# Attention epilogues spread anew over ScalarE and VectorE, and the combT transposes moved into the expert loop

**Profile.** One profiled execution on the slowest core, in us unless ns is written; L12 is line 12 of the kernel. 1 busy time (PEld: TensorE's weight loads), 2 busy tenths in 40 slices (PEclk: granted clock), 3 DMA queues, 4 the chain that ended last, 5 costly groups with the idle time before them and its releaser, 6 DMA issues.

```text
span 6150.6 us, 65986 instructions; the slowest of 8 cores (6129.4 to 6150.6 us)
## 1 busy us (share of the span) xinstructions
PE 5031.7 (82%) x24644; PEld 2342.4 (38%) x24644; DVE 1309.0 (21%) x3089; ACT 1620.8 (26%) x4195; POOL 190.0 (3%) x333
## 2 busy tenths in 40 slices
PE   3444444447999899989989998999899989998999
PEld 1222222223444344444434443444344434443444
DVE  1222222322112211221121112111211121112111
ACT  1444444432121211222122122121211222122121
POOL 0000000000000000000000000000000000000000
PEclk9666666668999899999989998999899989998999
DMA  8777777012334333423432423334333332432333
GB/s 167 178 181 178 188 186 178 25 54 115 153 130 162 124 144 151 166 113 122 160 147 113 167 116 147 151 132 160 124 147 148 134 147 115 167 131 109 151 132 127
DMA packets 101255, 867.31 MB, mean 141 GB/s; under 512 B 9552, under 2 KB 9552, under 8 KB 65360
## 3 DMA queue, kind: packets, MB, share of 16 engines
q0 software_dynamic: 76048, 787.00, 37.6%
q1 hardware_dynamic: 24896, 76.09, 3.6%
HBM read 837.91 MB, written 103.02 MB: 153 GB/s over the span
## 4 chain that ended last, share of the span: by engine, by line
PE 71%; ACT 3%; DVE 1%; issue 1%; DMA 1%; ACTq 0%; DVEq 0%; SPq 0%
PE psf L1040 24%; PE psf L983 22%; PE psf L987 22%; PE psf L846 2%; ACT silu_sb L999 1%; ACT xln_bf L161 1%; PE psb L765 1%; DMA x_sb<-x 1%; DVE h_sb L1009 1%; ACT ucp_sb L1000 1%; DVE combT L775 0%; DVE xln2T L779 0%; ACT L151 0%; ACT sqdump L132 0%; ACT sqdump L135 0%
## 5 line engine op out<-in xcount | busy, mean ns | idle before, releaser
L1040 PE MATMUL psf<-wring,h_sb 128*128 128x512 bf16 x6336 | 1464.7, 395 | 153.1 <-DVE h_sb L1009 153.1
L983 PE MATMUL psf<-xln2T,wring 128*128 128x512 bf16 x6336 | 1510.2, 381 | 0.2
L987 PE MATMUL psf<-xln2T,wring 128*128 128x512 bf16 x6336 | 1503.6, 380 | 0.0
L999 ACT ACTIVATE silu_sb<-psf 128x512 bf16<-128x512 f32 x792 | 472.8, 597 | 3288.4 <-PE psf L987 3288.3
L1040 PEld LDWEIGHTS psf<-wring,h_sb 128*128 128x128 bf16 x6336 | 635.9, 101 | 981.9 <-issue 301.6
L987 PEld LDWEIGHTS psf<-xln2T,wring 128*128 128x128 bf16 x6336 | 622.2, 98 | 755.1 <-issue 13.6
L983 PEld LDWEIGHTS psf<-xln2T,wring 128*128 128x128 bf16 x6336 | 621.9, 98 | 754.0 <-issue 13.4
L1009 DVE TENSOR_TENSOR h_sb<-silu_sb,ucp_sb 128x512 bf16<-128x512 bf16 x792 | 336.8, 425 | 2429.6 <-ACT ucp_sb L1000 2429.6
L1056 DVE SCALAR_TENSOR_TENSOR x_sb<-psf,c_sb,x_sb 128x512 f32<-128x512 f32 x576 | 432.7, 751 | 1119.9 <-PE psf L1040 1119.9
L1000 ACT CAST ucp_sb<-psf 128x512 bf16<-128x512 f32 x792 | 460.8, 582 | 0.0
L476 PE MATMUL psf<-v_sb,am 128*128 128x64 bf16 x512 | 47.8, 233 | 312.0 <-DVE am L523 251.5
(11 more groups left out here) (100 smaller groups left out, 2028.8 us busy)
## 6 DMA issues: line engine op xcount, KB each, us to landing
wring<-wbf POOLq DMA_DIRECT2D x216, 2816.0 KB, 10.3
wbf<-stg POOLq DMA_DIRECT2D x36, 1408.0 KB, 5.9
x_sb<-x SPq DMA_DIRECT2D x64, 512.0 KB, 6.5
stg<-wg POOLq DMA_DIRECT2D x16, 1408.0 KB, 11.2
stg<-wu POOLq DMA_DIRECT2D x16, 1408.0 KB, 10.6
out<-x_sb SPq DMA_DIRECT2D x32, 512.0 KB, 13.6
wbf<-stg POOLq DMA_DIRECT2D x9, 1536.0 KB, 6.1
stg<-wd POOLq DMA_DIRECT2D x8, 1536.0 KB, 12.1
```

The costliest lines, as they stand in the source:

```text
L983: t.matmul(gb, wring[:, wg0 + dt * IFF + it * C:wg0 + dt * IFF + (it + 1) * C], xln2T[:, dt * SC:(dt + 1) * SC], start=(dt == 0), stop=(dt ...
L987: ins = t.matmul(ub, wring[:, wu0 + dt * IFF + it * C:wu0 + dt * IFF + (it + 1) * C], xln2T[:, dt * SC:(dt + 1) * SC], start=(dt == 0), st ...
L999: sc.activation(silu_sb[:, (it % 2) * SC:(it % 2 + 1) * SC], gb, AF.Silu)
L1040: ins = t.matmul(db, h_sb[:, hb + it * SC + tloc * C:hb + it * SC + (tloc + 1) * C], wring[:, wd0 + it * D + dc * 512:wd0 + it * D + (dc + ...
```

**Starting point.**

| what | before |
|---|---|
| median of 3 runs | 6148.69 us (6147.02 to 6259.43) |
| profiled execution, its own time | 6152.19 us |
| span of the slowest core in it | 6150.6 us |
| PE busy | 5031.7 us (82%) |
| ACT busy | 1620.8 us (26%) |
| DVE busy | 1309.0 us (21%) |
| 250 to 1500 us: PE, ACT, DVE busy; granted clock | 614.48, 545.51, 360.14 us; 0.65 |
| 1600 to 6150 us: PE, ACT, DVE busy; granted clock | 4242.77, 970.96, 882.03 us; 0.96 |

**Reference program.**

```python
x = x + attn(layernorm(x))      # Q,K,V per head (16 heads of 64)
   # scores = einsum('bhle,bhme->bhlm', Q, K) * Dm / 8 ; out = scores @ V
   # Dm[l,m] = g_h**(l-m) for l >= m, else 0
   # c = (out - mean) / sqrt(var + eps), mean and var over (64, 4096) of a head
   # combined = c * gn_weight + gn_bias ; return combined @ Wout
x = x + ffn(layernorm(x))
   # top-2 of 8 experts by softmax, normed; every expert computed for all tokens
   # eo = (silu(x @ wg_e) * (x @ wu_e)) @ wd_e ; plus sigmoid(gate) * shared expert
```

**Change tried.** In the attention steps the masking of the scores reads PSUM directly on VectorE, in place of a ScalarE copy to `asb` that VectorE then reads; and the combination of the inner and the cross product is made on VectorE alone, by one copy and four fused multiply-adds per step, in place of four ScalarE multiplies and one VectorE add. In the second stage the transposes of the next tile's attention output, with their evictions into `combT`, are emitted one eighth at a time behind experts 1 to 8 of the current tile; the first tile keeps the old place.

```diff
-                    sc.copy(asb[:, ar0:ar0 + 4 * C], a_bank)
                     for hi, h in enumerate(heads):
                         ins = sc.mul(ku_sb[...], psb[...], gcols[:, NH + h:NH + h + 1])
...
+                def v_1(v, ..., tgt=pea_p1[m], ...):
+                    v.wait_ge(S("pea").h, tgt)
...
+                    ins = v.tensor_tensor(amr[:, :], a_bank,
+                                          dmask[:, hg * 4 * C:(hg * 4 + 4) * C], ALU.mult)
-                def v_1(v, ..., tgt=scku_m[m], ...):
-                    v.wait_ge(S("scku").h, tgt)
...
-                    ins = v.tensor_tensor(amr[:, :], asb[:, ar0:ar0 + 4 * C],
-                                          dmask[:, hg * 4 * C:(hg * 4 + 4) * C], ALU.mult)
...
-                def s_oc(sc, ...):
-                    sc.wait_ge(S("pea").h, tgt)
-                    sc.drain()
-                    for hi, h in enumerate(heads):
-                        ins = sc.mul(t1g[:, t0 + hi * HE:t0 + (hi + 1) * HE],
-                                     oio[:, 256 + hi * HE:256 + (hi + 1) * HE],
-                                     gcols[:, h:h + 1])
-                    ins.then_inc(S("scoc").h, 1)
...
                 def v_2(v, ...):
                     v.wait_ge(S("pea").h, tgt)
-                    v.wait_ge(S("scoc").h, octgt)
-                    v.tensor_add(comb_sb[:, ccx * D + hg * 4 * HE:ccx * D + (hg + 1) * 4 * HE],
-                                 t1g[:, t0:t0 + 4 * HE], oio[:, 0:4 * HE])
+                    v.tensor_copy(oicp[:, oir0:oir0 + 4 * HE], oio[:, 0:4 * HE])
+                    v.drain()
+                    for hi, h in enumerate(heads):
+                        v.scalar_tensor_tensor(
+                            comb_sb[:, ccx * D + h * HE:ccx * D + (h + 1) * HE],
+                            oio[:, 256 + hi * HE:256 + (hi + 1) * HE],
+                            gcols[:, h:h + 1],
+                            oicp[:, oir0 + hi * HE:oir0 + (hi + 1) * HE],
+                            ALU.mult, ALU.add)
                     for hi, h in enumerate(heads):
                         ins = v.scalar_tensor_tensor(tf32[tr, tc], tf32[tr, tc], gC_imm[h], ...)
...
+        def emit_combT_group(dt, src_t, dst, scale_cols, shift_cols, ld_tgt):
+            reg = psb2[:, (dt % 2) * 1024:(dt % 2) * 1024 + 512]
+            def ttr(t, ...):      # TensorE
+                if dt == 0:
+                    t.wait_ge(S("sld").h, ld_tgt)
+                if banktgt >= 1:
+                    t.wait_ge(vc.h, banktgt)
+                for tt in range(4):
+                    ins = t.transpose(reg[:, tt * C:(tt + 1) * C],
+                                      src_t[:, tt * D + dt * C:tt * D + (dt + 1) * C],
+                                      eye[:, :])
...
+            def tev(v, ...):      # VectorE
+                v.wait_ge(pe.h, tgt)
+                ins = v.tensor_scalar(dst[:, dt * SC:(dt + 1) * SC], reg[:, :],
+                                      scale_cols[:, dt:dt + 1], shift_cols[:, dt:dt + 1],
+                                      ALU.mult, ALU.add)
...
-            emit_t512b(combt_sb, combT, s12[:, 0:8], s12[:, 8:16])
-            combT_done = S("vct").n
-            pet_tr_done = S("pet").n
+            if t_i == 0:
+                emit_t512b(combt_sb, combT, s12[:, 0:8], s12[:, 8:16])
+                combT_done = S("vct").n
+                pet_tr_done = S("pet").n
+            else:
+                combT_done = pipe_state["combT_done"]
+                pet_tr_done = pipe_state["pet_tr_done"]
...
             for e in range(NEXP):
...
+                if t_i + 1 < NTILE and e >= 1:
+                    gdt = e - 1
+                    petn, vctn = emit_combT_group(gdt, combt_sb, combT,
+                                                  s12[:, 0:8], s12[:, 8:16],
+                                                  pipe_state["ldc_tgt"])
```

More of the change, by code:

```diff
@@ L115, in build_nc @@
                  "gcv0", "gcv1", "gcs0", "gcs1", "sstA", "sstB",
-                 "scku", "sctb", "scq", "scoc"):
+                 "scku", "sctb", "scq"):
         sems[name] = Sem(nc, es, name)
@@ L309, in build_nc @@
         am2 = sb1("am2", [C, 2 * 4 * C], BF16)
-        asb = sb1("asb", [C, 2 * 4 * C], BF16)
-        t1g = sb1("t1g", [C, 2 * 4 * HE], F32)
         S("sld").n += 64
@@ L417, in build_nc @@
             scku_m = {}
-            scoc_m = {}
             sctb_m = att_state.setdefault("sctb_m", {})
@@ L466, in t_p2 @@
                          kur0=kur0, vtgt=vca_v1[m], kutgt=scku_m[m],
-                         octgt=scoc_m.get(m - 2, 0),
                          tbtgt=sctb_m.get(ab_iter[0] + m - 4, 0)):
@@ L470, in t_p2 @@
                     t.wait_ge(S("scku").h, kutgt)
-                    if octgt:
-                        t.wait_ge(S("scoc").h, octgt)
                     if tbtgt:
@@ L502, in emit_v1, with v_1, s_ku @@
                 kur0 = p * 4 * HE
-                def s_ku(sc, heads=heads, a_bank=a_bank, ktr0=ktr0, kur0=kur0,
-                         ar0=(m % 2) * 4 * C, tgt=pea_p1[m]):
+                def v_1(v, hg=hg, heads=heads, a_bank=a_bank, amr=amr,
+                        tgt=pea_p1[m], stgt=(spill_tgt_prev if m == 0 else 0)):
+                    v.wait_ge(S("pea").h, tgt)
+                    if stgt:
+                        v.wait_ge(S("sst").h, stgt)
+                    ins = v.tensor_tensor(amr[:, :], a_bank,
+                                          dmask[:, hg * 4 * C:(hg * 4 + 4) * C], ALU.mult)
+                    ins.then_inc(S("vca").h, 1)
+                S("vca").n += 1
+                vca_v1[m] = S("vca").n
+                em("vector", v_1)
+                def s_ku(sc, heads=heads, ktr0=ktr0, kur0=kur0, tgt=pea_p1[m]):
                     sc.wait_ge(S("pea").h, tgt)
                     sc.drain()
-                    sc.copy(asb[:, ar0:ar0 + 4 * C], a_bank)
                     for hi, h in enumerate(heads):
@@ L516, in emit_v1 @@
                 em("scalar", s_ku)
-                def v_1(v, hg=hg, amr=amr, ar0=(m % 2) * 4 * C,
-                        tgt=scku_m[m], stgt=(spill_tgt_prev if m == 0 else 0)):
-                    v.wait_ge(S("scku").h, tgt)
-                    if stgt:
-                        v.wait_ge(S("sst").h, stgt)
-                    ins = v.tensor_tensor(amr[:, :], asb[:, ar0:ar0 + 4 * C],
-                                          dmask[:, hg * 4 * C:(hg * 4 + 4) * C], ALU.mult)
[L525 to L528, removed]
             def emit_v2(m):
@@ L535, in emit_v2, with v_2 @@
                 u_bank = bank(4 if p == 0 else 1)
-                def s_oc(sc, heads=heads, oio=oio_bank, t0=(m % 2) * 4 * HE,
-                         tgt=pea_p2[m]):
-                    sc.wait_ge(S("pea").h, tgt)
-                    sc.drain()
-                    for hi, h in enumerate(heads):
-                        ins = sc.mul(t1g[:, t0 + hi * HE:t0 + (hi + 1) * HE],
-                                     oio[:, 256 + hi * HE:256 + (hi + 1) * HE],
-                                     gcols[:, h:h + 1])
-                    ins.then_inc(S("scoc").h, 1)
[L546 to L552, removed]
-                    v.wait_ge(S("scoc").h, octgt)
-                    v.tensor_add(comb_sb[:, ccx * D + hg * 4 * HE:ccx * D + (hg + 1) * 4 * HE],
-                                 t1g[:, t0:t0 + 4 * HE], oio[:, 0:4 * HE])
+                def v_2(v, ccx=ccx, heads=heads, oio=oio_bank, ub=u_bank,
+                        oir0=(m % 2) * 4 * HE, tgt=pea_p2[m]):
+                    v.wait_ge(S("pea").h, tgt)
+                    v.tensor_copy(oicp[:, oir0:oir0 + 4 * HE], oio[:, 0:4 * HE])
+                    v.drain()
+                    for hi, h in enumerate(heads):
+                        v.scalar_tensor_tensor(
[4 more added lines that the diff above has]
+                            ALU.mult, ALU.add)
                     for hi, h in enumerate(heads):
@@ L754, in build_nc, with ttr, tev @@
         next_piece = 3
+        def emit_combT_group(dt, src_t, dst, scale_cols, shift_cols, ld_tgt):
+            pe, vc = S("pet"), S("vct")
+            reg = psb2[:, (dt % 2) * 1024:(dt % 2) * 1024 + 512]
+            def ttr(t, dt=dt, reg=reg, banktgt=vc.n - 1, ld_tgt=ld_tgt):
+                if dt == 0:
[6 more added lines that the diff above has]
+                                      eye[:, :])
+                ins.then_inc(pe.h, 1)
+            pe.n += 1
+            em("tensor", ttr)
+            def tev(v, dt=dt, reg=reg, tgt=pe.n):
+                v.wait_ge(pe.h, tgt)
+                ins = v.tensor_scalar(dst[:, dt * SC:(dt + 1) * SC], reg[:, :],
+                                      scale_cols[:, dt:dt + 1], shift_cols[:, dt:dt + 1],
+                                      ALU.mult, ALU.add)
+                ins.then_inc(vc.h, 1)
+            vc.n += 1
+            em("vector", tev)
+            return pe.n, vc.n
         def emit_t512b(src_t, dst, scale_cols=None, shift_cols=None):
```

(7 more changed lines are left out.)

**Forecast.** Attention was taken to be bound by ScalarE's in-order queue, with VectorE the limit afterwards. 6149 less 224 (attention) less 15 (tile boundaries) is 5910 us; it predicted 5908 us, range 5865 to 5965.

**Effect.** Faster: a run takes 4.0% less time than it did.

The kernel after takes 5911.37 us (median of 9 runs, lowest 5898.76), against 6154.14 us for the kernel before in 10 runs. The ratio is 0.9598, with a 95% interval of 0.9586 to 0.9611: about 247 us less, and 243 us between the two medians.

What follows compares the result with a forecast made beforehand.

Steps and rivals of the forecast that it cites:

- ScalarE's in-order queue bounds attention: Attention before the change: ScalarE works through all of each 4.35 us step but 1.17 us waiting for VectorE's state update.
- VectorE becomes the limit, 2.6 us per step: Attention after: mask 0.69, copy 0.36, multiply-adds 0.60, state updates 0.60, drain and waits 0.35 us; ScalarE keeps 1.6 us.
- just about: Attention after: the cross-engine loop spans two steps and some 5 us, so it was said to fit just about.
- The 224 us forecast for 128 steps: Attention's gain: 4.35 less 2.6 is 1.75 us per step, over 128 steps 224 us.
- The loop closing in each step, about 4.5 us: Rival in attention: engine loop closes every step, attention gains nothing, about 6130 us; a result within 2% got 0.05.
- GpSimd's conversion doesn't cap this, 60 us to spare: Stage 1: weight conversion had ended 286.9 us before the stage did, so some 60 us stay spare after the gain.
- Net about 2 us per tile boundary, 15 us: Stage 2, 7 boundaries: 5.9 us wait becomes about 1.7, less seven transpose groups at some 0.3 us each.
- What the forecast held for only possible: Tile boundaries: up to as much again as the 15 us if TensorE starts Wout at a higher clock.

**Why the prediction was right.**

It forecast 5908 us (5865 to 5965); 5911.37 came out. The direction and the mechanism in attention were right. Two sizes were off, against each other.

**The main cause: the chain between ScalarE and VectorE in attention no longer closes within each step.** A step took 4.35 us before (4.27 on average) and 2.55 us on average after, and the 8 chunks of 16 steps became 216 us shorter; with the attention part alone the kernel took 5950 us, 200 us less than before. Before, VectorE could mask the scores only when ScalarE had copied them and scaled K (it waited 2.40 us in each step), ScalarE's queue stood behind a `tbf` copy that waited 1.17 us for VectorE's state update, and that update stood behind ScalarE's four multiplies (0.58 us of wait). Either link is enough. With the score copy put back alone a step took 4.62 us and the kernel 6131 to 6148 us; with the four multiplies put back alone 3.89 us and 6060 us. In the first of these ScalarE had 2.2 us of work in 4.62. So it wasn't ScalarE's load that held the kernel, but the order in which two in-order queues waited for each other. Without both links the chain runs over two steps, 5.11 us long, and two such chains overlap.

**"ScalarE's in-order queue bounds attention": right in the word "in-order", too loose as a sum of work.** A step of 4.35 us held 3.1 us of ScalarE work (0.48 + 0.93 + 0.93 + 0.76). A reader who takes away the 1.4 us of moved work and stops there gets 2.9 us; with either link left, the kernel is still at 3.9 or 4.6.

**"VectorE becomes the limit, 2.6 us per step": the number nearly right, its reason not quite.** VectorE's step, without a pause, is 2.4 us. The forecast was 2.6 us of work and waits. The mask took 0.677 us (0.69 said), the 128x256 copy 0.418 (0.36, as half of the 128x512 one), four combinations about 0.78 from start to start (0.60), four updates about 0.52 (0.60), and almost nothing was needed for waits (0.35 said). Every other step VectorE waits 0.23 us for TensorE, which waits for `ku`: the two-step chain, which the prediction called "just about" fitting, is the longer by 0.3 us per two steps and sets 2.55. The Trainium skill, "VectorE: DVE Perf Modes", section "The TRN2 errata", gives an operation that reads PSUM a fixed cost in front of its elements, which halving the elements doesn't halve; the copy at 0.418 us against half of 0.692 agrees. The 224 us forecast for 128 steps came near the 216 measured partly by luck: 1.75 us per step was 2.6 taken from 4.35, where 2.55 should have been taken from the average of 4.27, and chunk beginnings and ends were not in it.

**The loop closing in each step, about 4.5 us, named as the strongest way to fail:** it doesn't occur in the changed kernel. A loop of nearly that length, 4.62 us, does occur as soon as the score copy alone is put back, but by another path: from `ku` through VectorE's mask, not through TensorE's products. The prediction had no reason from the rows why the loop would not close; the reason is that the mask, which stands ahead of the combination in VectorE's queue, now waits for TensorE alone, and that the combination needs nothing from ScalarE.

**"GpSimd's conversion doesn't cap this, 60 us to spare": right that it is no cap; that 63.2 us are left on the slowest core is luck.** Stage 1 gained 201 us there and not 224, which alone would leave 85; but the conversions ended at 1098.8 us in place of 1076.6. Over the 8 cores 43 to 63 us are left.

**The traffic costs something, which the prediction left out.** A chunk's score products wait for a copy of the odd heads' Q and K through DMA. This wait is 80.9 us over all chunks before and 90.4 us after (means of 8 cores; 86.8 and 104.6 on the slowest ones), since seven of the shorter chunks and part of the eighth, not six, now share the DMA engines with the conversions. With the conversions cut to 12 of 27 pieces the wait fell to 75.6 us, and to the shortest, some 8.3 us, in each chunk after the last conversion, and stage 1 became 16 us shorter. So 216 us became 206 as a mean of the cores, and 201 between the slowest. The Trainium skill, "DMA: Bandwidth & Descriptors", section "Issuing engines are not separate DMA queues", says that transfers started by different engines run on the same 16 DMA engines and interleave; the copies from SyncE slowed by GpSimd's conversions agree.

**"Net about 2 us per tile boundary, 15 us": mis-sized, it was 39 as a mean of the 8 cores (45 between the slowest).** The wait before `Wout` fell by 4.2 us as said (5.88 to 1.66). The seven groups of transposes between experts cost 0.22 us each, not 0.3. What the forecast held for only possible came in full: `Wout` started at 2.4 GHz and took 13.9 us in place of 16.2, since TensorE no longer had a stretch of transposes with pauses ahead of it, 2.94 us busy in 5.8, near whose end the granted clock went from 1.00 to 0.50. With the transposes alone moved, `Wout`'s busy time was 114.4 us in place of 130.1, as in the kernel after. By terms over 7 boundaries: 29.5 us for the wait and 15.7 for `Wout`, less 10.8 for the transposes in their new place. That is 34 of the 39 us; the other 5, of which the `gate` and `up` products took 2.7 us less, no run settled. (The `down` products took 6.7 us less between the slowest cores, but that is a difference between cores: as a mean of the 8 they took 1459.8 us before and after.)

The two errors, 18 us too much for stage 1 and 24 us too little for stage 2 (23 and 30 between the slowest cores), nearly cancel. That the total came out within 4 us is luck; it is better than its parts.

**What to carry to other kernels.**

Where two engines with in-order queues feed each other, draw the loop through both queues and count over how many steps it closes, before adding up each engine's work. Moving work to the other engine can pay even where it makes that engine the fuller one (here VectorE, with 2.4 us in a step against 1.7 of ScalarE), if it cuts the edge that closes the loop in every step; moving only half of it can bring a small part of the gain, or a loss. And small TensorE work with pauses in front of a dense block can be paid twice, once itself (here 5.88 us) and once in the clock of what follows (here 2.3 us).

**What the runs showed that was not expected.**

- The halves of the attention change don't add up. Up to the first load of stage 2, as means of 8 cores, it is 1355.0 us before; with only the multiplies moved 1376.4, a loss of 21 us; with only the score copy moved 1295.5, a gain of 60; with both 1148.5, a gain of 206. With the score copy kept on ScalarE, attention is slower than before the change (about 73.8 against 71.0 us per chunk), though the sums of work of both engines are smaller than the step.
- The transposes of 128x128 took 219 ns each behind the experts, all 224 of them. At the seven boundaries of the kernel before 172 of 224 took 216 to 219 ns too, and the last four to eight of each boundary mostly 311 to 314 ns, where the granted clock had fallen to 0.50. The Trainium skill, "TensorE: Matmul & The Clock Gate", section "Part 4: PE-mode transpose", says that the full clock doesn't engage for transposes. The clock did fall during a stretch of them with pauses here, but it stayed at 1.00 through four of them right behind dense products, and they ran faster at it.
- With the gain in stage 1, the conversions are 43 to 63 us from being the limit there, by core; a further gain of that size in attention would meet them.
